# Attention row maxima taken two heads at a time from two double banks, and the weighted sum issued in two halves of 256 queries

## The chip, the cores and the metric

The program runs on one core of a Trainium2 chip. The metric is the device time in microseconds of one execution; three runs of the kernel before took 4701.28, 4701.75 and 4704.15 us, median 4701.75.

## The reference, cut to what matters

Four transformer-like layers follow each other on x (2048 tokens, width 256, 16 heads of 16). Five attentions are in them: two of the 2048 tokens on themselves, three of the 2048 tokens on a context of 1601 tokens. Each of them computes

```
scores = einsum('bqhd,bkhd->bhqk', q, k) * 1/sqrt(16)
w = softmax(scores, axis=-1)
out = einsum('bhqk,bkhd->bqhd', w, v)
```

Around the attentions stand layer norms, projections, two feed-forward blocks and a block of experts. The change touches none of those.

## The kernel before, in words

`attention_phase` runs five times, with nk = 2048 keys or 1601 keys. The work is cut into 16 units (NU): a chunk of 512 queries (CH) by a group of 4 heads (HG). Of every unit two things are computed.

The first is the row maximum of the scores, since the softmax subtracts it. Scores are computed with the queries on the partitions: one **piece** is one matmul (L764) of 128 queries by 512 keys of one head into one bank of `mxp`, which has four banks, and one VectorE operation (L882) takes its maximum. The two heads of a pair lie in rows 0 to 63 and 64 to 127 of `qst` and `kst`; e is the half. With 2048 keys a unit has 64 pieces. With 1601 keys it has 48, and 4 shorter ones (L768, L885) for the last 66 keys, each of four matmuls. When a unit's pieces are done, L890 joins their maxima, and after the first pieces of the next unit a **turn** follows: a transpose on TensorE (L753), two VectorE operations (L870, L873), and from SyncE's queue two steps of DMA that put the negated maxima as two further rows into `qst` (L725, L730). `max_stream` writes the order of pieces and turns down; n counts in it.

The second is the attention itself, in **slots** G, one for each 128 keys of each unit: four scores (L781), now with the keys on the partitions, one of each head, in three banks `scores`; four exponentials on ScalarE (L855) into `probs`, which has two buffers; and `weigh` (L792), which adds the weighted sum of the slot before to the bank `acc`: one matmul for each head, of 512 queries, in its own 32 columns of the array. As the data are fp32, the trace has two matmuls for each of them, so 8 in a slot. After a unit's last slot ScalarE copies `acc` out (L842); the first `weigh` of the next unit waits for that.

TensorE's order is written out in lines 804 to 834. First FIRST pieces are taken, with the projection of v (L800) in between: the prologue. Then every slot issues score, two pieces, score, score, the other pieces that are due, score, and then `weigh(G - 1)`. The number of pieces due is spread evenly: PER_UNIT items (65, or 53) over KT slots (16, or 13). Where a score and a neighbouring piece lie in different halves of the rows, they run side by side. The stream of pieces ends before the slots do, since FIRST of them were taken ahead; in the slots of the last unit the scores use the four banks of `mxp` too (`score_bank`).

The waits: a piece waits until the piece four places before it is taken (L750), a score until the exponential three places before it has read its bank (L780), `weigh` until the exponentials of its slot are done (L788), and an exponential until the `weigh` before the last is done with its buffer of `probs` (L852). Each engine does its instructions in the order of the program.

Of the kernel before, what the change touches and what calls it, by code (L numbers as in the profile page):

```python
# [5 lines left out]
F32 = mybir.dt.float32  # L6
# [3 lines left out]
ALU = mybir.AluOpType  # L10
# [640 lines left out]
def max_stream(nk):  # L651

    whole, (_, rest) = piece_keys(nk)
    out, starts, turns = [], [], {}
    for u in range(NU):
        starts.append(len(out))
        pieces = []
        for i in range(HP):
            for qt in range(QT):
                pieces += [("part", u, i, qt, k, e) for k in range(len(whole)) for e in range(HALVES)]  # L660
                if rest and qt == 1:
                    pieces += [("rest", u, i, 0, len(whole), e) for e in range(HALVES)]
        for n, piece in enumerate(pieces):
            out.append(piece)
            if n == TURN_AFTER - 1 and u:
                turns[u - 1] = len(out)
                out.append(("turn", u - 1))
    turns[NU - 1] = len(out)
    out.append(("turn", NU - 1))
    return out, starts, turns  # L670


def attention_phase(nc, m, nk, masked, values, operands):
# [11 lines left out]
    NP = len(whole) + (rest > 0)  # L685
    items = HG * QT
    stream, starts, turns = max_stream(nk)
    LEAD = 16
    FIRST = turns[0] + LEAD - TURN_AFTER
    PER_UNIT = starts[2] - starts[1]  # L690

    with ExitStack() as ctx:
# [8 lines left out]
        mparts = sb("mparts", [items, 2, PARTS, P], F32R)  # L701
        scores = ctx.enter_context(nc.psum_tensor(f"at{m.uid}_scores", [P, 3, CH], F32))
        acc = ctx.enter_context(nc.psum_tensor(f"at{m.uid}_acc", [P, CH], F32))
        mxp = ctx.enter_context(nc.psum_tensor(f"at{m.uid}_mxp", [P, 4, CH], F32))
        LAST = (NU - 1) * HG * KT

        def score_bank(h):

            if h < LAST:
                return scores[:, h % 3, :]  # L710
            return mxp[:, (h - LAST) % 7, :] if (h - LAST) % 7 < 4 else scores[:, (h - LAST) % 7 - 4, :]

        def score_user_before(h):

# [29 lines left out]

        @block.tensor
        def _(pe):
            def take_piece(n):

                what, u, *at = stream[n]
                pe.wait_ge(s_mt.sem, s_mt.at(n - 3))  # L750
                if what == "turn":
                    pe.wait_ge(s_nm.sem, s_nm.at(u + 1))
                    last = pe.transpose(mxp[0:items, n % 4, 0:P], mmax[:, u % 2, :, :].rearrange("p e n -> p (e n)"),  # L753
                                        m.ident[:, :])
                else:
                    i, qt, part, e = at
                    c, g = divmod(u, NG)
                    rows = slice(HALF_ROWS * e, HALF_ROWS * e + MAX_ROW)
# [3 lines left out]
                    if what == "part":  # L762
                        key, width = whole[part]
                        last = pe.matmul(mxp[:, n % 4, 0:width], qst[rows, u % QRING, i, qt * P:(qt + 1) * P],  # L764
                                         kst[rows, g, i, key:key + width], start=True, stop=True)
                    else:
                        for t in range(QT):
                            last = pe.matmul(mxp[:, n % 4, t * rest:(t + 1) * rest],  # L768
                                             qst[rows, u % QRING, i, t * P:(t + 1) * P],
                                             kst[rows, g, i, rest_key:nk], start=True, stop=True)  # L770
# [12 lines left out]

            def weigh(G):
                U, s = divmod(G, KT)
                g = U % NG
                r = tile_rows(nk, s)
                pe.wait_ge(s_p.sem, s_p.at(HG * (G + 1)))  # L788
                if s == 0:
                    pe.wait_ge(s_acc.sem, s_acc.at(U))  # L790
# [12 lines left out]

            pe.wait_ge(s_init.sem, s_init.at(NCONST))
            t = 0
            for n in range(FIRST):
                take_piece(n)
                if n % 3 == 2 and t < KT:
                    project_v(t)
                    t += 1  # L810
            assert t == KT
            pe.wait_ge(s_tk.sem, s_tk.at(KT))
            if vb is not None:
                pe.wait_ge(s_vb.sem, s_vb.at(KT))
            pe.wait_ge(s_ones.sem, s_ones.at(1))
            n, h = FIRST, 0
            for G in range(NU * KT):
                U, s = divmod(G, KT)
                end = min(FIRST + (G + 1) * PER_UNIT // KT, len(stream))
                if s == 0:  # L820
                    pe.wait_ge(s_mi.sem, s_mi.at(32 * (U + 1)))
                odd = 1
                if n < end and stream[n][0] != "turn":
                    odd = 1 - stream[n][-1]
                for j, pieces in ((odd, 2), (1 - odd, 0), (2 + odd, end), (3 - odd, 0)):
                    score(U, s, j, h).then_inc(s_st.sem, 1)
                    order.append(j)
                    h += 1
                    for _ in range(min(pieces, end - n)):
                        take_piece(n)  # L830
                        n += 1
                if G:
                    weigh(G - 1)
            weigh(NU * KT - 1)


        @block.scalar
# [25 lines left out]
        def _(dve):  # L863
            for n in range(len(stream)):
                what, u, *at = stream[n]
                if what == "turn":
                    dve.wait_ge(s_mx.sem, s_mx.at(n + 1))
                    if u > 1:
                        dve.wait_ge(s_mo.sem, s_mo.at(16 * (u - 1)))
                    nc.vector.tensor_scalar(mparts[:, u % 2, 0, :], mxp[0:items, n % 4, 0:P], -1.0, None, ALU.mult  # L870
                                            ).then_inc(s_m1.sem, 1)
                    dve.wait_ge(s_m1.sem, s_m1.at(u + 1))
                    nc.vector.scalar_tensor_tensor(out=mparts[:, u % 2, 1, :], in0=mxp[0:items, n % 4, 0:P], scalar=-1.0,  # L873
                                                   in1=mparts[:, u % 2, 0, :].bitcast(F32), op0=ALU.mult,
                                                   op1=ALU.subtract).then_inc(s_mt.sem, 1)
                    continue
                i, qt, part, e = at
                if n == starts[u]:
                    dve.wait_ge(s_nm.sem, s_nm.at(u - 1))
                dve.wait_ge(s_mx.sem, s_mx.at(n + 1))  # L880
                if what == "part":
                    nc.vector.reduce_max(mpart[:, u % 2, e, i * QT + qt, part:part + 1], mxp[:, n % 4, 0:whole[part][1]],  # L882
                                         AX).then_inc(s_mt.sem, 1)
                else:
                    nc.vector.reduce_max(mpart[:, u % 2, e, i * QT:(i + 1) * QT, part],  # L885
                                         mxp[:, n % 4, 0:QT * rest].rearrange("p (t n) -> p t n", n=rest),
                                         AX).then_inc(s_mt.sem, 1)
                if n + 1 == (starts + [turns[NU - 1]])[u + 1]:
                    dve.wait_ge(s_mt.sem, s_mt.at(n + 1))
# [1044 lines left out]
```

## Time and profile before

| | |
|---|---|
| runs, us | 4701.28, 4701.75, 4704.15 (median 4701.75) |
| profiled execution, us | 4704.45, of which the span is 4702.6 |
| mean granted TensorE clock | 0.946 of 2.4 GHz |
| TensorE matmul busy | 4271.7 us (91%), 24152 instructions |
| VectorE busy | 3455.5 us (73%), 6168 instructions |
| ScalarE busy | 2813.6 us (60%), 5356 instructions |
| L882, maxima | 4352 operations, 2706.6 us busy |
| L792, weighted sum | 9088 matmuls, 1214.4 us busy |

Busy times of one group are the union of its instructions, each measured from its start to its end. Matmuls overlap, and so do neighbouring VectorE operations by a little; the time from one start to the next says what one costs in a row of them. "Idle before" is what an engine waited ahead of an instruction, with the instruction that released it; PEld is TensorE's weight load.

### The profile page before, as it was taken

Reading aid. Unit: us, or ns where it says so; the run is one execution under the profiler, and the core shown is the slowest. Engines: PE = TensorE matmul, PEld = TensorE weight load, DVE = VectorE, ACT = ScalarE, POOL = GpSimd, SP = SyncE. Lnnn points to the kernel's source line nnn. Section 1 sums busy time; section 2 is a strip of 40 time slices with the busy share of each in tenths; the row PEclk is TensorE's granted clock in tenths of the full one; section 3 lists DMA queues with packets and bytes.
Section 4 is the critical chain, followed back from the end, with each engine's and each line's share of the span. In section 5 each row is a group of like instructions: output and inputs, shape, how many; then the busy total and the mean of one; then the engine's idle time right before and its main releaser. Section 6 shows DMA issues by size and latency. Waiting matters only on the chain. (4 is left out here: it accounts for less than half of the span.)

```text
span 4702.6 us, 64190 instructions
## 1 busy us (share of the span) xinstructions
PE 4271.7 (91%) x24152; PEld 2081.8 (44%) x24152; DVE 3455.5 (73%) x6168; ACT 2813.6 (60%) x5356; POOL 244.8 (5%) x190
## 2 busy tenths in 40 slices
PE   5799999879999896999988999869999986999998
PEld 2333333434444473444444478723333343444447
DVE  4799999569999556999942224569999954999954
ACT  2377777627777642777752224317777761777764
POOL 2000000100000121000010000110000012000012
PEclk8799999979999997999998989979999996999999
DMA  5500000150000005000000010160000006000001
GB/s 162 94 12 12 8 12 9 37 110 12 16 12 12 22 25 105 16 12 12 12 11 30 0 36 1 37 113 12 8 12 12 9 28 120 12 12 12 15 5 38
DMA packets 80695, 145.03 MB, mean 31 GB/s; under 512 B 16721, under 2 KB 34706, under 8 KB 77983
## 3 DMA queue, kind: packets, MB, share of 16 engines
q1 hardware_dynamic: 72084, 121.49, 10.1%
q10 hardware_dynamic: 8302, 19.44, 2.7%
q8 instruction: 191, 3.13, 0.3%
q14 instruction: 118, 0.97, 0.1%
HBM read 96.61 MB, written 44.27 MB: 30 GB/s over the span
## 5 line engine op out<-in xcount | busy, mean ns | idle before, releaser
L882 DVE TENSOR_REDUCE at_mpart<-at_mxp 128x1 f32<-128x512 f32 x4352 | 2706.6, 682 | 232.1 <-PE at_mxp L764 218.9
L855 ACT ACTIVATE at_probs<-at_scores 128x512 f32<-128x512 f32 (+1 forms) x4377 | 2278.1, 607 | 613.3 <-PE at_scores L781 611.8
L781 PE MATMUL at_scores<-qst,kst 64*128 64x512 f32 (+1 forms) x4377 | 1594.9, 449 | 46.4 <-ACT at_probs L855 10.2
L764 PE MATMUL at_mxp<-kst,qst 62*128 62x512 f32 x4352 | 1372.2, 438 | 93.3 <-PEq L470 85.6
L781 PEld LDWEIGHTS at_scores<-qst,kst 64*128 64x128 f32 (+1 forms) x4377 | 717.7, 184 | 1379.1 <-ACT at_probs L855 1277.6
L792 PE MATMUL at_acc<-at_probs,at_vst 128*32 128x512 f32 (+1 forms) x9088 | 1214.4, 606 | 22.1 <-ACT at_probs L855 17.6
L764 PEld LDWEIGHTS at_mxp<-kst,qst 62*128 62x128 f32 x4352 | 723.2, 190 | 252.1 <-issue 96.7
L792 PEld LDWEIGHTS at_acc<-at_probs,at_vst 128*32 128x32 f32 (+1 forms) x9088 | 179.1, 108 | 327.0 <-ACT at_probs L855 220.1
L519 PE MATMUL pj_ps<-attn,w 128*128 128x512 f32 x256 | 126.4, 640 | 50.7 <-DVE attn L550 47.2
L1023 DVE RECIPROCAL op_rd<-op_po 128x16 f32<-128x16 f32 x80 | 18.7, 233 | 206.8 <-PE op_po L976 206.6
L1691 DVE TENSOR_TENSOR ex_hid_low<-ctxT,ex_hid_high 128x512 fp32r<-128x512 f32 x56 | 38.7, 691 | 139.6 <-ACT ex_hid_high L1626 139.6
L389 POOL TENSOR_SCALAR nm_xn<-x_sb,x_mean_var,nm_rstd 128x256 f32<-128x256 f32 x32 | 41.9, 1317 | 1870.3 <-DVE nm_rstd L370 1870.3
L1187 DVE TENSOR_TENSOR ff_hid_low<-ff_hid,ff_hid_high 128x512 fp32r<-128x512 f32 x64 | 47.5, 745 | 102.6 <-ACT ff_hid_high L1174 102.6
L610 ACT CAST pj_parts<-attn 128x512 fp32r<-128x512 f32 (+1 forms) x48 | 27.9, 587 | 158.3 <-issue 65.1
L1622 ACT ACTIVATE ctxT<-ex_pu,mod 128x512 f32<-128x512 f32 x56 | 38.5, 688 | 140.0 <-PE ex_pu L1585 121.7
L847 ACT COPY at_vst<-at_scores 128x256 f32<-128x256 f32 (+1 forms) x71 | 26.5, 373 | 154.1 <-PE at_scores L800 154.1
L1327 DVE TENSOR_REDUCE ev_mx<-ev_ps 128x1 f32<-128x1601 f32 x16 | 29.2, 1825 | 120.2 <-PE ev_ps L1278 120.2
L580 DVE TENSOR_TENSOR pj_parts<-attn,pj_parts 128x512 fp32r<-128x512 f32 (+1 forms) x48 | 30.9, 645 | 108.6 <-ACT pj_parts L610 108.4
L1167 ACT ACTIVATE ff_hid<-ff_pu,mod 128x512 f32<-128x512 f32 x64 | 44.2, 690 | 103.8 <-PE ff_pu L1126 103.8
L1278 PE MATMUL ev_ps<-k2T,q2T 128*128 128x512 f32 (+1 forms) x256 | 100.8, 550 | 4.6 <-ACT ev_probs L1353 3.8
L519 PEld LDWEIGHTS pj_ps<-attn,w 128*128 128x128 f32 x256 | 52.0, 207 | 116.0 <-issue 61.8
L1353 ACT ACTIVATE ev_probs<-ev_ps,ev_nb 128x1601 f32<-128x1601 f32 x16 | 25.5, 1597 | 121.9 <-DVE ev_nb L1329 121.9
(221 smaller groups left out, 3876.8 us busy)
## 6 DMA issues: line engine op xcount, KB each, us to landing
qst<-q_parts SPq DMA_DIRECT2D x450, 64.0 KB, 2.3
q_parts<-pj_parts SPq DMA_DIRECT2D x40, 512.0 KB, 6.2
k_parts<-pj_parts SPq DMA_DIRECT2D x34, 512.0 KB, 4.8
kst<-k_parts ACTq DMA_DIRECT2D x36, 200.1 KB, 12.1
kst<-k_parts SPq DMA_DIRECT2D x36, 200.1 KB, 11.4
kst<-k_parts ACTq DMA_DIRECT2D x24, 256.0 KB, 15.3
kst<-k_parts SPq DMA_DIRECT2D x24, 256.0 KB, 14.7
qst<-m_scratch SPq DMA_DIRECT2D x160, 8.0 KB
```

The source lines that it names most:

```text
L389: nc.gpsimd.tensor_scalar(xn[:, t, :], m.x[:, t, :], m.x_mean_var[:, t, 0:1], rstd[:, t:t + 1], ALU.subtract, ALU.mult).then_inc(s_np.sem, 1)
L519: last = pe.matmul(ps[:, i % 4, 0:n], w[k], x[k], start=(k == 0), stop=(k == KD - 1))
L764: last = pe.matmul(mxp[:, n % 4, 0:width], qst[rows, u % QRING, i, qt * P:(qt + 1) * P], kst[rows, g, i, key:key + width], start=True, sto ...
L781: return pe.matmul(score_bank(h)[0:r, :], kst[rows, U % NG, j // 2, s * P:s * P + r], qst[rows, U % QRING, j // 2, :], start=True, stop=True)
L792: last = pe.matmul(acc[32 * j:32 * j + 2 * DH, :], vst[0:r, s, g * HG + j, :], probs[0:r, G % 2, j, :], start=(s == 0), stop=(s == KT - 1))
L855: nc.scalar.activation(probs[0:r, G % 2, order[h], :], score_bank(h)[0:r, :], ACT.Exp, scale=1.0 / DH ** 0.5).then_inc(s_p.sem, 1)
L882: nc.vector.reduce_max(mpart[:, u % 2, e, i * QT + qt, part:part + 1], mxp[:, n % 4, 0:whole[part][1]], AX).then_inc(s_mt.sem, 1)
L1167: nc.scalar.activation(hid[:, i % RG, :], pu[:, i % RU, :], ACT.Gelu, bias=cols(m.mod, b1_col + f)).then_inc(s_g.sem, 1)
L1187: nc.vector.tensor_tensor(hr[1][:, i % RG, :], hid[:, i % RG, :], hr[0][:, i % RG, :].bitcast(F32), ALU.subtract).then_inc(s_hl.sem, 1)
L1278: last = pe.matmul(ps[:, b, 0:n], qT[:, k, t * P:(t + 1) * P], kT[:, k, b * CH:b * CH + n], start=(k == 0), stop=(k == KD - 1))
L1622: nc.scalar.activation(hid[:, :], pu[:, i % RU, :], ACT.Silu, bias=cols(m.mod, bias)).then_inc(s_g.sem, 1)
L1691: nc.vector.tensor_tensor(h2[1][:, i % RG, :], hid[:, :], h2[0][:, i % RG, :].bitcast(F32), ALU.subtract).then_inc(s_hl.sem, 1)
```

## The change

The unit of the maxima becomes the pair of heads. `mxp` is two double banks in place of four single ones. `take_pair` issues the matmuls of both halves, and one VectorE operation takes both maxima: 128 x 2 x 512 elements in, 128 x 2 out. A pair waits until the pair two places before it is taken. A unit with 2048 keys has 32 pairs, one with 1601 keys 24 and 2 short ones. FIRST and TURN_AFTER are adapted: the prologue takes 40 items (before 80) or 34 (before 68).

`weigh` gets a second argument, and issues 256 of the 512 queries: half 0 waits as before and stands in the middle of the slot, half 1 at its end. A slot is now: score 1, a pair, score 0, `weigh` half 0, score 3, the other items due, score 2, `weigh` half 1.

```diff
-TURN_AFTER = 3
+TURN_AFTER = 2
...
-                pieces += [("part", u, i, qt, k, e) for k in range(len(whole)) for e in range(HALVES)]
+                pieces += [("part", u, i, qt, k) for k in range(len(whole))]
...
-    LEAD = 16
+    LEAD = 8
...
-        mxp = ctx.enter_context(nc.psum_tensor(f"at{m.uid}_mxp", [P, 4, CH], F32))
+        mxp = ctx.enter_context(nc.psum_tensor(f"at{m.uid}_mxp", [P, 2, HALVES, CH], F32))
...
-                pe.wait_ge(s_mt.sem, s_mt.at(n - 3))
+                pe.wait_ge(s_mt.sem, s_mt.at(n - 1))
...
+                    for t in range(1 if what == "part" else QT):
+                        for e in range(HALVES):
+                            rows = slice(HALF_ROWS * e, HALF_ROWS * e + MAX_ROW)
+                            if what == "part":
+                                key, width = whole[part]
+                                last = pe.matmul(mxp[:, n % 2, e, 0:width], qst[rows, u % QRING, i, qt * P:(qt + 1) * P],
+                                                 kst[rows, g, i, key:key + width], start=True, stop=True)
+                            else:
+                                last = pe.matmul(mxp[:, n % 2, e, t * rest:(t + 1) * rest],
+                                                 qst[rows, u % QRING, i, t * P:(t + 1) * P],
+                                                 kst[rows, g, i, rest_key:nk], start=True, stop=True)
...
-            def weigh(G):
+            def weigh(G, half):
...
+                queries = slice(half * CH // 2, (half + 1) * CH // 2)
+                if half == 0:
+                    pe.wait_ge(s_p.sem, s_p.at(HG * (G + 1)))
+                    if s == 0:
+                        pe.wait_ge(s_acc.sem, s_acc.at(U))
                 for j in range(HG):
-                    last = pe.matmul(acc[32 * j:32 * j + 2 * DH, :], vst[0:r, s, g * HG + j, :],
-                                     probs[0:r, G % 2, j, :], start=(s == 0), stop=(s == KT - 1))
-                last.then_inc(s_av.sem, 1)
+                    last = pe.matmul(acc[32 * j:32 * j + 2 * DH, queries], vst[0:r, s, g * HG + j, :],
+                                     probs[0:r, G % 2, j, queries], start=(s == 0 and half == 0),
+                                     stop=(s == KT - 1 and half == 1))
+                if half == 1:
+                    last.then_inc(s_av.sem, 1)
...
-                if n % 3 == 2 and t < KT:
+                if n % 2 == 1 and t < KT:
...
-                for j, pieces in ((odd, 2), (1 - odd, 0), (2 + odd, end), (3 - odd, 0)):
+                for j, taken in ((1, 1), (0, 0), (3, end), (2, 0)):
...
+                    if G and j == 0:
+                        weigh(G - 1, 0)
                 if G:
-                    weigh(G - 1)
+                    weigh(G - 1, 1)
...
-                    nc.vector.reduce_max(mpart[:, u % 2, e, i * QT + qt, part:part + 1], mxp[:, n % 4, 0:whole[part][1]],
+                    nc.vector.reduce_max(mpart[:, u % 2, :, i * QT + qt, part], mxp[:, n % 2, :, 0:whole[part][1]],
                                          AX).then_inc(s_mt.sem, 1)
```

## Rows read from the trace of the kernel before

**Rows 1.** Windows: busy us and instructions of each engine, granted clock, DMA share, GB/s
```profile
300.00:400.00 100.00, 98.61 (x604) 38.10 (x598) 93.75 (x156) 78.16 (x152) 0.00 (x0) 1.00 0.03 10
```
**Rows 2.** Timeline of TensorE, one slot: start us, us, engine, line, instruction
```profile
402.49 0.50 PE L781 MATMUL at_scores<-qst,kst 64*128 64x512 f32 x1
...
402.83 0.40 PE L781 MATMUL at_scores<-qst,kst 64*128 64x512 f32 x1
...
403.74 0.49 PE L781 MATMUL at_scores<-qst,kst 64*128 64x512 f32 x1
404.16 1.07 PE L792 MATMUL at_acc<-at_probs,at_vst 128*32 128x512 f32 x8
...
404.62 0.61 PE L792 MATMUL at_acc<-at_probs,at_vst 128*32 128x512 f32 x4
...
405.16 0.50 PE L781 MATMUL at_scores<-qst,kst 64*128 64x512 f32 x1
```
**Rows 3.** Timeline of ScalarE and VectorE in the same slot
```profile
403.09 0.60 ACT L855 ACTIVATE at_probs<-at_scores 128x512 f32<-128x512 f32 x1 [0.60 <-PE at_scores L781]
...
403.09 2.07 ACT L855 ACTIVATE at_probs<-at_scores 128x512 f32<-128x512 f32 x4 [0.60 <-PE at_scores L781]
...
403.06 2.48 DVE L882 TENSOR_REDUCE at_mpart<-at_mxp 128x1 f32<-128x512 f32 x4 [0.18 <-PE at_mxp L764]
```
**Rows 4.** Timeline of TensorE: a v projection (L800); a slot without pieces
```profile
170.72 1.13 PE L800 MATMUL at_scores<-v_weights,attn 128*128 128x256 f32 x4
...
852.68 0.40 PE L781 MATMUL at_mxp<-qst,kst 64*128 64x512 f32 x2
...
853.00 1.07 PE L792 MATMUL at_acc<-at_probs,at_vst 128*32 128x512 f32 x8
```
**Rows 5.** Page, costliest groups: count, busy us, mean ns, idle before
```profile
L882 DVE TENSOR_REDUCE at_mpart<-at_mxp 128x1 f32<-128x512 f32 x4352 | 2706.6, 682 | 232.1 <-PE at_mxp L764 218.9
...
L885 DVE TENSOR_REDUCE at_mpart<-at_mxp 128x4 f32<-128x264 f32 x192 | 77.8, 426 | 26.8 <-PE at_mxp L768 26.8
...
L1327 DVE TENSOR_REDUCE ev_mx<-ev_ps 128x1 f32<-128x1601 f32 x16 | 29.2, 1825 | 120.2 <-PE ev_ps L1278 120.2
```
**Rows 6.** Timeline of TensorE, the slot with a turn
```profile
499.15 0.49 PE L781 MATMUL at_scores<-qst,kst 64*128 64x512 f32 x1
499.57 0.28 PE L753 MATMUL at_mxp<-ident_sb,at_mmax 128*16 128x128 f32 x1
499.78 0.50 PE L764 MATMUL at_mxp<-kst,qst 62*128 62x512 f32 x1
...
501.81 0.50 PE L781 MATMUL at_scores<-qst,kst 64*128 64x512 f32 x1
```
**Rows 7.** Timeline of TensorE, a slot with five items
```profile
504.48 0.50 PE L781 MATMUL at_scores<-qst,kst 64*128 64x512 f32 x1
...
507.46 0.50 PE L781 MATMUL at_scores<-qst,kst 64*128 64x512 f32 x1
```
**Rows 8.** Timeline of ScalarE where a unit's sum is copied out
```profile
510.25 0.59 ACT L842 COPY attn<-at_acc 128x512 f32<-128x512 f32 x1
```
**Rows 9.** Timeline of TensorE, a short piece (66 keys)
```profile
1161.15 0.53 PE L768 MATMUL at_mxp<-kst,qst 62*128 62x66 f32 x4
```
**Rows 10.** Instructions of L764 and L781, attention one, then two: ns min/median/max, first and last start
```profile
L764 PE MATMUL at_mxp<-kst,qst x1024: 386/398/792, 155.4 to 840.8; 62*128 62x512 f32 x171
...
L781 PE MATMUL at_scores<-qst,kst x987: 386/492/792, 204.5 to 882.4; 64*128 64x512 f32 x198
...
L764 PE MATMUL at_mxp<-kst,qst x768: 386/396/792, 997.6 to 1555.8; 62*128 62x512 f32 x192
...
L781 PE MATMUL at_scores<-qst,kst x801: 383/474/792, 1039.7 to 1591.0; 64*128 64x512 f32 x148, 64*65 64x512 f32 x13
```
**Rows 11.** Timeline of TensorE in a last unit, in its steady stretch
```profile
871.22 1.06 PE L792 MATMUL at_acc<-at_probs,at_vst 128*32 128x512 f32 x8 [0.23 <-ACT at_probs L855]
...
873.18 1.06 PE L792 MATMUL at_acc<-at_probs,at_vst 128*32 128x512 f32 x8 [0.23 <-ACT at_probs L855]
```

More of the change, by code:

```diff
@@ L659, in max_stream @@
             for qt in range(QT):
-                pieces += [("part", u, i, qt, k, e) for k in range(len(whole)) for e in range(HALVES)]
+                pieces += [("part", u, i, qt, k) for k in range(len(whole))]
                 if rest and qt == 1:
-                    pieces += [("rest", u, i, 0, len(whole), e) for e in range(HALVES)]
+                    pieces += [("rest", u, i, 0, len(whole))]
         for n, piece in enumerate(pieces):
@@ L710, in score_bank @@
                 return scores[:, h % 3, :]
-            return mxp[:, (h - LAST) % 7, :] if (h - LAST) % 7 < 4 else scores[:, (h - LAST) % 7 - 4, :]
+            return mxp[:, (h - LAST) % 7 // 2, (h - LAST) % 7 % 2, :] if (h - LAST) % 7 < 4 else scores[:, (h - LAST) % 7 - 4, :]
         def score_user_before(h):
@@ L746, in _, with take_pair @@
         def _(pe):
-            def take_piece(n):
+            def take_pair(n):
                 what, u, *at = stream[n]
-                pe.wait_ge(s_mt.sem, s_mt.at(n - 3))
+                pe.wait_ge(s_mt.sem, s_mt.at(n - 1))
                 if what == "turn":
                     pe.wait_ge(s_nm.sem, s_nm.at(u + 1))
-                    last = pe.transpose(mxp[0:items, n % 4, 0:P], mmax[:, u % 2, :, :].rearrange("p e n -> p (e n)"),
-                                        m.ident[:, :])
+                    last = pe.transpose(mxp[0:items, n % 2, 0, 0:P],
+                                        mmax[:, u % 2, :, :].rearrange("p e n -> p (e n)"), m.ident[:, :])
                 else:
-                    i, qt, part, e = at
+                    i, qt, part = at
                     c, g = divmod(u, NG)
-                    rows = slice(HALF_ROWS * e, HALF_ROWS * e + MAX_ROW)
                     if n == starts[u]:
@@ L761, in take_piece @@
                         pe.wait_ge(s_k[g // 2].sem, s_k[g // 2].at(KLOAD))
[L762 to L770, printed above, removed]
+                    for t in range(1 if what == "part" else QT):
[9 more added lines that the diff above has]
+                                                 kst[rows, g, i, rest_key:nk], start=True, stop=True)
                 last.then_inc(s_mx.sem, 1)
@@ L821, in _ @@
                     pe.wait_ge(s_mi.sem, s_mi.at(32 * (U + 1)))
-                odd = 1
-                if n < end and stream[n][0] != "turn":
-                    odd = 1 - stream[n][-1]
-                for j, pieces in ((odd, 2), (1 - odd, 0), (2 + odd, end), (3 - odd, 0)):
+                for j, taken in ((1, 1), (0, 0), (3, end), (2, 0)):
                     score(U, s, j, h).then_inc(s_st.sem, 1)
@@ L828, in _ @@
                     h += 1
-                    for _ in range(min(pieces, end - n)):
-                        take_piece(n)
+                    for _ in range(min(taken, end - n)):
+                        take_pair(n)
                         n += 1
+                    if G and j == 0:
+                        weigh(G - 1, 0)
                 if G:
-                    weigh(G - 1)
-            weigh(NU * KT - 1)
+                    weigh(G - 1, 1)
+            for half in range(2):
+                weigh(NU * KT - 1, half)
         @block.scalar
@@ L869, in _ @@
                         dve.wait_ge(s_mo.sem, s_mo.at(16 * (u - 1)))
-                    nc.vector.tensor_scalar(mparts[:, u % 2, 0, :], mxp[0:items, n % 4, 0:P], -1.0, None, ALU.mult
+                    nc.vector.tensor_scalar(mparts[:, u % 2, 0, :], mxp[0:items, n % 2, 0, 0:P], -1.0, None, ALU.mult
                                             ).then_inc(s_m1.sem, 1)
                     dve.wait_ge(s_m1.sem, s_m1.at(u + 1))
-                    nc.vector.scalar_tensor_tensor(out=mparts[:, u % 2, 1, :], in0=mxp[0:items, n % 4, 0:P], scalar=-1.0,
+                    nc.vector.scalar_tensor_tensor(out=mparts[:, u % 2, 1, :], in0=mxp[0:items, n % 2, 0, 0:P], scalar=-1.0,
                                                    in1=mparts[:, u % 2, 0, :].bitcast(F32), op0=ALU.mult,
@@ L876, in _ @@
                     continue
-                i, qt, part, e = at
+                i, qt, part = at
                 if n == starts[u]:
```

9 lines of the change are left out of this document (3 added, 6 removed).

## The prediction

> **What bounds the kernel now.** I read the windows first. In a stretch inside an attention [rows 1] TensorE is busy 98.6 of 100 us at full granted clock, VectorE 93.8, ScalarE 78.2. A matmul that is issued counts as busy to its modelled end, so these shares name no bound. The timeline of one slot does [rows 2, 3]. Score 1 starts at 402.49; its exponential starts at 403.09 (0.60 later) and takes 0.60; the fourth score needs the first one's bank and starts at 403.74, 0.05 after that; the weighted sum starts at 404.16 (0.42), its second group of four at 404.62 (0.46), the next slot at 405.16 (0.54). The sum is 2.67 us, the whole slot: a loop TensorE, ScalarE, TensorE. The loose end is between the third score with the last pieces and 403.74, where TensorE streams little. VectorE waits 0.18 in each slot [rows 3], so it is close behind but not the bound.
>
> How much of the program is that? In the first attention the slots with pieces run from 204.5 to 840.8 [rows 10]: 960 items (of 1040, 80 are taken ahead) at 65 for 16 slots are 236.3 slots, 2.69 us each, 43.1 for a unit of 16. In the second they run from 1039.7 to 1555.8: 191.3 slots, 2.70 each, 35.1 for a unit of 13. There are two attentions of the first kind and three of the second: 1047 slots.
>
> **The new slot, step by step.** The middle of the slot now gets half a weighted sum in the place of the wait. I need four distances:
> - First pair of side-by-side matmuls to second: 0.34 (402.49 to 402.83) [rows 2].
> - Second pair to the weighted sum behind it: 0.32 (852.68 to 853.00) [rows 4], where a slot without pieces does just that.
> - First group of four to second: 0.46 with 512 queries. With 256 I take 0.24. Bounds: 0.23, the half, and 0.46, no gain at all. The nearest row has fp32 matmuls of 256 columns: four in 1.13 [rows 4], of which the last takes about 0.38 and the three distances about 0.25 each.
> - Second group to the next score: 0.54 less the 0.21 of streaming that is gone (half of 0.43, the group without its start-up), 0.33.
>
> Half a slot is 0.34 + 0.32 + 0.24 + 0.33 = 1.23, the slot 2.47. With the 0.46 as it is, it would be 3.3; if the two additional hand-overs between matmul shapes (about 0.11 each way) cost nothing, 2.25. I take 2.47, because all four come from rows of the same instructions.
>
> Here a page speaks against the change. Each entry and exit of the weighted sum goes from 64-row matmuls to 128x32 ones. The row shows it: 0.54 at the exit against 0.46 inside. The Trainium skill says in "TensorEngine Tiling (Array Packing)", Key Properties, that changing the tiling mode drains TensorE. It gives no price. By that rule halving doubles the drains, and the rows say about 0.2 us a slot; the trace agrees.
>
> Does anything in the new slot wait? Times from its start:
> - Exponentials: 1 at 0.60, 2 at 1.09 (spacing 0.49) [rows 3]. Score 3 starts at 1.23, so exponential 3 at 1.83, 4 at 2.32, done 2.92. Score 2, at 1.57, needs exponential 1, done 1.20: free. The next half 0 is due at 2.47 + 0.66 = 3.13 and needs exponential 4: free by 0.15.
> - VectorE. For one operation over 1024 elements: from 512 to 1601 elements duration grows from 682 to 1825 ns [rows 5], 1.05 ns an element, so 1.22 us; neighbours overlap by 0.08 (2.48 for four) [rows 3], so 1.14 apart. The short one (426 ns for 264 elements) [rows 5] lies on the same line, so neither several outputs nor several banks cost. Bounds: 1.14, and 1.36 for two single ones without overlap. At 1.14 two are 2.28 a slot, under 2.47: VectorE still waits. Its saving (2.40 to 2.28) buys nothing by itself. It would decide from 1.235 on.
> - Double banks. Pair A's maximum starts at 0.80 and ends at 2.02, pair B's starts at 2.04 and ends at 3.26, 0.79 of the next slot, where that bank is wanted at 1.23: free.
>
> So a plain slot falls from 2.67 to 2.47.
>
> **What the coarser pieces cost once per unit.**
> - Turn: before, it hid in the slot's wait (score 499.15, transpose 0.42 later, next 0.21 later, the next slot at 501.81, 2.66 as always) [rows 6]. Now it takes pair B's place behind score 3; score 2 comes at 1.86 alone, the sum 0.42 behind: +0.39.
> - The slot with three items (before: five items, 2.98 against 2.67) [rows 7]. The third wants the double bank that pair A's maximum holds until 2.07. It starts then and not at 1.57; score 2 at 2.41, half 1 at 2.74, next slot 3.31: +0.84. With 1601 keys the third item is a short pair, whose weights-bound matmuls (0.53 for four) [rows 9] add about 0.25: +1.1. The unit's other short pair: +0.4.
> - Copy of `acc`: ScalarE does it after exponential 4, 0.48 after that one's start, 2.80 to 3.39 (0.59) [rows 8]. Before, the sum that waits for it stood at the slot's end. Now half 0 is due at 3.13 and starts at 3.47: +0.34.
>
> 2048 keys: 16 x 2.47 + 0.39 + 0.84 + 0.34 = 41.1 against 43.1: 2.0 a unit, 14.8 units, -29.6. 1601 keys: 13 x 2.47 + 0.39 + 1.1 + 0.4 + 0.34 = 34.3 against 35.1: 0.7 a unit, 14.7 units, -10.7.
>
> **Prologue.** VectorE bounds it: 80 pieces in 204.5 - 155.4 = 49.1 us [rows 10], 0.60 each. Then 38 x 1.14 in place of 77 x 0.60, and 0.3 more to fill: -2.5 each. The projections stand between more maxima than before, but TensorE needs about 2.0 us for two pairs (0.34 each, and hand-overs) and a projection (1.13) [rows 4], VectorE 2.28.
>
> **Last unit.** Its slots have no pieces and last 1.96 (871.22 to 873.18) [rows 11], ScalarE's four exponentials. There the old order issued all four scores of a slot ahead of the waiting sum. Now scores 3 and 2 are queued behind half 0, which waits for exponential 4 of the slot before. Loop: 0.07, half a sum and exit 0.57, to the exponential 0.60, to the fourth 0.49, its end 0.61: 2.34. +0.38 for 15 or 12 slots: +5.6 and +4.5.
>
> **Sum.** 2048 keys: -29.6 - 2.5 + 5.6 = -26.5, twice: -53. 1601 keys: -10.7 - 2.5 + 4.5 = -8.7, three times: -26. Together -79. The profiled execution took 4704.45 (span 4702.6), 2.7 above the median of the runs, so -79 gives 4625 beside it and 4623 beside the median.
>
> **Rivals.**
> 1. VectorE becomes the bound, and it is slower. Its place is the two-bank maximum; it decides from 1.235 us apart and is slower than before from about 1.3. At the bound of 1.36: 32 x 1.36 + 0.9 = 44.4 a unit (+1.3), with 1601 keys 35.2 (+0.1), prologues +5 each, last units as above: about +91, 4793. For it: no row has a VectorE operation of 2 outputs over two banks, and VectorE is only 7% from the bound. Against: 1601 elements in one go lie on the line.
> 2. The hand-overs cost less. If the once-a-unit stalls are half as large (the third item or the copy finds slack that I don't see), 1.5 to 2.2 us a unit halve over 74 units: about -70 more, 4553. If TensorE's hand-overs overlap too, VectorE bounds at 2.28 and it goes under 4500. For it: before, the turn was hidden whole. Against: now TensorE is the bound, and nothing hides its own waits.
> 3. The gain is given back: each half costs 0.03 to 0.05 more than I take (start of 8 matmuls, waits of the sequencer). A slot of 2.54 is 1047 x 0.07 = 73 us back, 4696; one of 2.57 gives 4728: no difference or slightly slower. The same if half 0 still waits for exponential 4 (its slack is 0.15).
> 4. The pair's second matmul and score 0 don't run side by side: 0.24 more in each half, slot 2.95, near 5000. Against: score and piece start together at 402.49 and 402.83 [rows 2].
>
> **How the numbers follow.** Forecast 0.66, its own range 4590 to 4660 (0.03 a slot either way); rival 2 0.14; rival 3 0.11, split between no change and slower; rival 1 0.07; rival 4 0.02. The range that leaves out 2 in 10 is 4560 to 4700. A measurement tells 0.2% (9 us) from none. Faster 0.83, same 0.06, slower 0.11.
>
> **What would show it.** The slot: weighted-sum groups 1.23 apart, slots of 2.47, no TensorE wait for a bank before score 2, and VectorE waiting about 0.1 before each maximum. L882's mean at 1.22 us (1.36 or gapless VectorE means rival 1). A slot of about 3.3 and one of 2.9 in each unit, and half 0 waiting for L842 about 75 times. Last units at 2.34 a slot. The forecast is wrong if the groups of a half are 0.3 or more apart, if half 0 waits for exponentials in plain slots, or if last units stay at 1.96.

## The result, and the profile after

The changed kernel took 4587.19 us (median of 4, 4582.22 to 4591.17) against 4702.25 for the one before: ratio 0.9754, 95% interval 0.9737 to 0.9771. It is 115 us faster, where 79 were forecast (4623). That is inside the whole range, 4560 to 4700, and 3 us below the forecast's own range, 4590 to 4660. The profiled execution took 4584.73 us, span 4582.9, 119.7 less than before.

A window of the changed kernel, to set beside [rows 1] (busy us of TensorE, weight loads, VectorE, ScalarE, GpSimd, then granted clock, DMA share, GB/s):

```profile
300.00:400.00 100.00, 99.29 (x941) 36.73 (x937) 96.07 (x87) 86.19 (x159) 0.00 (x0) 1.00 0.04 10
```

ScalarE does 159 operations where it did 152, and its share rises from 78 to 86: the slots come faster, and the four exponentials of a slot overlap less than before (2.27 us for the four, before 2.07). VectorE has 87 operations in place of 156 and still is busier. Only the slot's timeline says why it is faster. TensorE in a plain slot, to set beside [rows 2]:

```profile
300.03 0.49 PE L782 MATMUL at_scores<-qst,kst 64*128 64x512 f32 x1
300.04 0.72 PE L766 MATMUL at_mxp<-kst,qst 62*128 62x512 f32 x2
300.38 0.40 PE L782 MATMUL at_scores<-qst,kst 64*128 64x512 f32 x1
300.70 0.64 PE L796 MATMUL at_acc<-at_probs,at_vst 128*32 128x256 f32 x8
301.27 0.50 PE L782 MATMUL at_scores<-qst,kst 64*128 64x512 f32 x1
...
301.62 0.40 PE L782 MATMUL at_scores<-qst,kst 64*128 64x512 f32 x1
301.94 0.64 PE L796 MATMUL at_acc<-at_probs,at_vst 128*32 128x256 f32 x8
302.51 0.49 PE L782 MATMUL at_scores<-qst,kst 64*128 64x512 f32 x1
```

Read the starts: 0.35 to the second pair of matmuls, 0.32 to the half sum, 0.57 for it and its exit: 1.24, and the same again. The slot is 2.48 (before 2.67; forecast 2.47). No line has an idle time in brackets: the last score, 2, at 301.62 no longer waits for an exponential. ScalarE in the same slot, to set beside [rows 3], and the pair's maximum on the page, beside [rows 5] (count, busy, mean ns, idle before):

```profile
300.62 2.27 ACT L861 ACTIVATE at_probs<-at_scores 128x512 f32<-128x512 f32 x4 [0.21 <-PE at_scores L782]
```
```profile
L888 DVE TENSOR_REDUCE at_mpart<-at_mxp 128x2 f32<-128x1024 f32 x2176 | 2634.2, 1225 | 204.5 <-PE at_mxp L766 186.9
```

1225 ns: VectorE's cost over two banks is the one forecast from the line through 512 and 1601 elements (1.22). VectorE's own row in that stretch shows no gap:

```profile
297.09 9.89 DVE L888 TENSOR_REDUCE at_mpart<-at_mxp 128x2 f32<-128x1024 f32 x8
```

The prediction named such a row as a sign of its rival 1. It is not one here: the maxima start 1.22 to 1.25 apart, at TensorE's pace of half a slot, and where VectorE does hold the others up it starts one every 1.13 or 1.14. A maximum that comes just in time leaves neither an idle time nor an overlap. The run with halved maxima, below, decides it.

Where the attentions' time went, from the first score, the first and last piece and the last copy of `acc` in each trace (us; beside it the forecast). The second column, the slots with pieces, is called the main stage below, and the third the end:

| attention | prologue | slots with pieces | the rest, to the end | forecast of the three |
|---|---|---|---|---|
| 1 (2048) | 49.1 to 45.3 | 636.3 to 608.9 | 45.8 to 48.6 | -2.5, -29.6, +5.6 |
| 2 (1601) | 42.1 to 38.7 | 516.1 to 500.5 | 39.6 to 41.7 | -2.5, -10.7, +4.5 |
| 3 (1601) | 40.9 to 39.0 | 515.5 to 501.5 | 39.6 to 41.7 | as 2 |
| 4 (2048) | 48.8 to 45.3 | 636.4 to 609.4 | 45.8 to 48.7 | as 1 |
| 5 (1601) | 54.2 to 38.7 | 515.7 to 501.8 | 39.6 to 41.7 | as 2 |
| sum | -28.1 (forecast -12.5) | -97.9 (-91) | +12.0 (+25) | |

The last 5.9 of the 119.7 lie outside the attentions. What is outside takes 1437.1 and 1436.9 us in the two traces of the kernel before, 1431.2 and 1429.8 in the two of the changed one, and 1430 to 1442 in all the later ones, though the code there is the same in all. Why is open.

The first and last starts for the first two attentions, beside [rows 10]:

```profile
L766 PE MATMUL at_mxp<-kst,qst x1024: 386/492/793, 152.7 to 806.9; 62*128 62x512 f32 x171
...
L782 PE MATMUL at_scores<-qst,kst x987: 387/492/793, 198.0 to 852.2; 64*128 64x512 f32 x198
...
L766 PE MATMUL at_mxp<-kst,qst x768: 386/492/794, 968.6 to 1507.8; 62*128 62x512 f32 x192
...
L782 PE MATMUL at_scores<-qst,kst x801: 386/491/792, 1007.3 to 1545.0; 64*128 64x512 f32 x148, 64*65 64x512 f32 x13
```

### The profile page after: what moved, and what is told of

Read it like the earlier page. It is cut to its first block and busy times, and to the rows that moved or that the text cites. A ratio compares the mean times of both kernels' runs of the same rounds, so it can differ in the third digit from the quotient of the medians.

```text
span 4582.9 us, 80094 instructions
## 1 busy us (share of the span) xinstructions
PE 4154.3 (91%) x33240; PEld 1971.3 (43%) x33240; DVE 3385.6 (74%) x3896; ACT 2935.3 (64%) x5356; POOL 245.5 (5%) x190
## 5 line engine op out<-in xcount | busy, mean ns | idle before, releaser
L888 DVE TENSOR_REDUCE at_mpart<-at_mxp 128x2 f32<-128x1024 f32 x2176 | 2634.2, 1225 | 204.5 <-PE at_mxp L766 186.9
L861 ACT ACTIVATE at_probs<-at_scores 128x512 f32<-128x512 f32 (+1 forms) x4377 | 2393.0, 596 | 414.5 <-PE at_scores L782 323.2
L782 PE MATMUL at_scores<-qst,kst 64*128 64x512 f32 (+1 forms) x4377 | 1650.6, 452 | 2.6 <-ACT at_probs L861 2.6
L766 PE MATMUL at_mxp<-kst,qst 62*128 62x512 f32 x4352 | 1545.0, 455 | 116.7 <-PEq L470 85.0
L796 PE MATMUL at_acc<-at_probs,at_vst 128*32 128x256 f32 (+1 forms) x18176 | 1454.8, 392 | 36.6 <-ACT attn L848 22.6
L782 PEld LDWEIGHTS at_scores<-qst,kst 64*128 64x128 f32 (+1 forms) x4377 | 661.4, 184 | 916.1 <-ACT at_probs L861 826.7
L796 PEld LDWEIGHTS at_acc<-at_probs,at_vst 128*32 128x32 f32 (+1 forms) x18176 | 360.6, 108 | 838.6 <-issue 445.6
L766 PEld LDWEIGHTS at_mxp<-kst,qst 62*128 62x128 f32 x4352 | 615.8, 188 | 187.4 <-issue 110.1
L1697 DVE TENSOR_TENSOR ex_hid_low<-ctxT,ex_hid_high 128x512 fp32r<-128x512 f32 x56 | 38.7, 691 | 139.5 <-ACT ex_hid_high L1632 139.5
```

Of the source, the lines that this page charges most:

```text
L766: last = pe.matmul(mxp[:, n % 2, e, 0:width], qst[rows, u % QRING, i, qt * P:(qt + 1) * P], kst[rows, g, i, key:key + width], start=True, ...
L796: last = pe.matmul(acc[32 * j:32 * j + 2 * DH, queries], vst[0:r, s, g * HG + j, :], probs[0:r, G % 2, j, queries], start=(s == 0 and half ...
L861: nc.scalar.activation(probs[0:r, G % 2, order[h], :], score_bank(h)[0:r, :], ACT.Exp, scale=1.0 / DH ** 0.5).then_inc(s_p.sem, 1)
L888: nc.vector.reduce_max(mpart[:, u % 2, :, i * QT + qt, part], mxp[:, n % 2, :, 0:whole[part][1]], AX).then_inc(s_mt.sem, 1)
```

## The experiments

**The maxima in pairs alone.**

`weigh_whole` is the old `weigh`: all 512 queries at once.

```diff
-                    if G and j == 0:
-                        weigh(G - 1, 0)
                 if G:
-                    weigh(G - 1, 1)
+                    weigh_whole(G - 1)
...
```

> The maxima by pairs as in the changed kernel, the weighted sum whole and at the slot's end as before. Theory (the slot is bound by the loop score, exponential, score, weighted sum, and the gain is the half sum put into its wait): plain slots stay at 2.67 us; the coarser pairs only cost, about 1 us a unit at the slot with three items; prologues 3 us shorter. About 4745, slower than before (4720 to 4770). Rival (the gain comes from VectorE's fewer, longer operations): plain slots near 2.5, 4640 or less.

Measured: 4755.82, ratio 1.0109 (1.0078 to 1.0141), so about 1% slower than before. Its plain slot (TensorE):

```profile
303.16 0.50 PE L782 MATMUL at_scores<-qst,kst 64*128 64x512 f32 x1
...
304.40 0.50 PE L782 MATMUL at_scores<-qst,kst 64*128 64x512 f32 x1
304.83 1.07 PE L810 MATMUL at_acc<-at_probs,at_vst 128*32 128x512 f32 x8
305.83 0.50 PE L782 MATMUL at_scores<-qst,kst 64*128 64x512 f32 x1
```

It is the old slot within 0.01: 2.67, the last score 1.24 in, the sum 0.43 behind. The main stages take 647.0 and 528.2 us in attentions 1 and 2 (before 636.3 and 516.1), the slot with three items 3.71. Half as many operations on VectorE brought nothing to the slot. The rival falls. The total says less than the slots do: the five ends take 26 us more than before, and in the four long ones (51.8 and 46.7 us, before 45.8 and 39.6) the granted clock was low, 0.57 from 850 to 870 us in the first.

**The halves alone**, on the kernel before, with four single banks and one maximum for each.

```diff
+                    if G and len(order) % 4 == 2:
+                        weigh(G - 1, 0)
                 if G:
-                    weigh(G - 1)
+                    weigh(G - 1, 1)
...
```

> The kernel before with four single banks and one maximum for each, and only the weighted sum in two halves. Theory: plain slots 2.48 as in the changed kernel, since VectorE's four maxima take 2.40; the slot with five items loses 0.3 and not 0.8, since a piece may run ahead by four; about 4565 (4550 to 4580), faster than the changed kernel but for the prologues. Rival (the merged maximum makes the gain): 4690 or more.

Measured: 4590.44, ratio 0.9763 (0.9732 to 0.9793): all of the gain. TensorE's plain slot:

```profile
300.64 0.50 PE L781 MATMUL at_scores<-qst,kst 64*128 64x512 f32 x1
...
301.88 0.50 PE L781 MATMUL at_scores<-qst,kst 64*128 64x512 f32 x1
...
302.56 0.64 PE L795 MATMUL at_acc<-at_probs,at_vst 128*32 128x256 f32 x8
303.12 0.50 PE L781 MATMUL at_scores<-qst,kst 64*128 64x512 f32 x1
```

2.48 again, and the main stages are shorter than with pairs (600.4 and 495.1 against 608.9 and 500.5). The total was expected at 4565 (4550 to 4580) and missed by 25; 17 of that are prologues, 48.7, 42.4 and 48.7 us with 1601 keys where about 41 were assumed. The run on the prologue below takes that up.

**Both halves at the slot's end.**

```diff
-                    if G and j == 0:
-                        weigh(G - 1, 0)
                 if G:
+                    weigh(G - 1, 0)
                     weigh(G - 1, 1)
```

> The changed kernel with both halves of the weighted sum one behind the other at the slot's end. Theory: the loop is back and four short groups take 0.06 more than two long ones: plain slots 2.73, about 65 above the run with pairs only, 4810. Rival (halving itself makes the sum cheaper, or overlaps its ends): the same as pairs only or lower.

Measured: 4748.33, ratio 1.0096 (1.007 to 1.0122), the same as pairs alone, where 4810 was expected. The loop is back, as the theory said; but four short groups cost no more than two long ones, as the rival said. I had priced them 0.06 too high:

```profile
304.44 0.49 PE L782 MATMUL at_scores<-qst,kst 64*128 64x512 f32 x1
...
306.11 1.07 PE L796 MATMUL at_acc<-at_probs,at_vst 128*32 128x256 f32 x16
307.11 0.50 PE L782 MATMUL at_scores<-qst,kst 64*128 64x512 f32 x1
```

Sixteen matmuls of 256 queries take 1.00 from start to next score, as eight of 512 do. So halving costs nothing in itself. The changed slot spends 1.14 on the two halves (0.57 each) and enters the sum twice: against one visit that is 0.14 more for groups and exit and 0.11 for the entry, where 0.11 each was forecast. Halving alone brings nothing; the middle position makes the gain, if the piece put there is small enough, as the next run shows.

**The whole sum in the middle.**

```diff
                     if G and j == 0:
-                        weigh(G - 1, 0)
-                if G:
-                    weigh(G - 1, 1)
+                        weigh_whole(G - 1)
```

> The changed kernel with the whole weighted sum in the middle of the slot, behind score 0. Theory: one hand-over less, but a second loop decides: exponential 4 of the slot before, whole sum 1.0, score 3, exponentials 3 and 4: 0.07 + 1.0 + 0.54 + 0.49 + 0.6 = 2.70 a slot, 4740 to 4790. Rival (only the streaming and the hand-overs of TensorE count): 2.28, VectorE's bound, about 4400.

Measured: 4834.79, ratio 1.0281 (1.0254 to 1.0309). TensorE and ScalarE:

```profile
306.22 0.49 PE L782 MATMUL at_scores<-qst,kst 64*128 64x512 f32 x1
...
307.40 0.49 PE L782 MATMUL at_scores<-qst,kst 64*128 64x512 f32 x1
307.89 1.06 PE L810 MATMUL at_acc<-at_probs,at_vst 128*32 128x512 f32 x8
308.89 0.49 PE L782 MATMUL at_scores<-qst,kst 64*128 64x512 f32 x1
```
```profile
306.75 2.07 ACT L870 ACTIVATE at_probs<-at_scores 128x512 f32<-128x512 f32 x4 [0.60 <-PE at_scores L782]
```

The loop is closed as expected: score 3 at 306.22, its exponential 0.53 later, the fourth 0.49 behind it and 0.60 long, the sum at 307.89, 1.00 to the next score 3. The sum is 2.67, forecast 2.70. The mechanism held and the total was 45 above the expected range (4740 to 4790). The ends of the five attentions, which I had left as they were, take 52 us more together than in the changed kernel. About 40 of them are this same loop, which holds the slots without pieces at 2.66 where the changed kernel's take 2.24 (57.7 against 48.6 in the first attention). The other 12 are in two ends in which TensorE's clock was low for a while; seven slots of the second end (58.0) take 3.83, and there it was granted 0.50:

```profile
1620.00:1635.00 15.00, 12.01 (x52) 2.81 (x48) 0.00 (x0) 7.93 (x17) 0.00 (x0) 0.50 0.00 0
```

One hand-over less is worth nothing where the sum waits for an exponential that its own predecessor held up. Half a sum leaves this second loop at 2.24, as the last units of the changed kernel show, under TensorE's own 2.48.

**The last unit with the whole sum behind all four scores.**

```diff
-                    if G and j == 0:
+                    if G and j == 0 and U < NU - 1:
                         weigh(G - 1, 0)
-                if G:
+                if G and U < NU - 1:
                     weigh(G - 1, 1)
+                elif G:
+                    weigh_whole(G - 1)
...
```

> The changed kernel, but in the slots of the last unit the weighted sum is whole and stands behind all four scores, as before. Theory (there half 0, waiting for exponential 4, keeps scores 3 and 2 from being issued ahead): those slots fall from 2.24 to 1.96, 4 us for each attention with 2048 keys and 3 with 1601, about 17 below the changed kernel. Rival (the last unit is slower for another reason, such as the hand-overs alone): slots stay above 2.1.

Measured: 4568.1, ratio 0.9717 (0.9695 to 0.9739), 19 below the changed kernel where 17 were expected; ends of 44.3 and 38.0 us, 20 less over the five. First the changed kernel's last unit (TensorE), then this one's, beside [rows 11]:

```profile
831.42 0.64 PE L796 MATMUL at_acc<-at_probs,at_vst 128*32 128x256 f32 x8 [0.17 <-ACT at_probs L861]
831.99 0.50 PE L782 MATMUL at_scores<-qst,kst 64*128 64x512 f32 x2
...
833.66 0.64 PE L796 MATMUL at_acc<-at_probs,at_vst 128*32 128x256 f32 x8 [0.17 <-ACT at_probs L861]
```
```profile
835.39 1.06 PE L810 MATMUL at_acc<-at_probs,at_vst 128*32 128x512 f32 x8 [0.23 <-ACT at_probs L874]
...
837.35 1.06 PE L810 MATMUL at_acc<-at_probs,at_vst 128*32 128x512 f32 x8 [0.23 <-ACT at_probs L874]
```

In the first, half 0 waits for an exponential and the scores at 831.99 stand behind it: 2.24 a slot. In the second all four are issued ahead: 1.96, ScalarE's pace.

**The third item behind half 1.**

```diff
-                for j, taken in ((1, 1), (0, 0), (3, end), (2, 0)):
+                for j, taken in ((1, 1), (0, 0), (3, 1), (2, 0)):
...
+                while n < end:
+                    take_pair(n)
+                    n += 1
```

> The changed kernel, but the third item of a slot is issued behind the second half of the weighted sum and not before score 2. Theory (it waits for the double bank until 2.07 us into the slot, with score 2 and half 1 queued behind it): the slot of 3.29 falls to 2.81, since at 2.48 the bank has long been free; 75 of them, 36 us below the changed kernel. Rival (the third item costs its own work and not a wait): no change.

Measured: 4583.15, ratio 0.9751 (0.9725 to 0.9777): no difference to the changed kernel's 0.9754, where 36 us less were expected. A miss. First the slot in the changed kernel, then here (TensorE):

```profile
279.08 0.50 PE L782 MATMUL at_scores<-qst,kst 64*128 64x512 f32 x1
...
280.33 1.31 PE L766 MATMUL at_mxp<-kst,qst 62*128 62x512 f32 x4
...
282.36 0.50 PE L782 MATMUL at_scores<-qst,kst 64*128 64x512 f32 x1
```
```profile
280.24 0.50 PE L782 MATMUL at_scores<-qst,kst 64*128 64x512 f32 x1
...
282.72 0.50 PE L766 MATMUL at_mxp<-kst,qst 62*128 62x512 f32 x2
283.06 0.40 PE L782 MATMUL at_scores<-qst,kst 64*128 64x512 f32 x1
283.52 0.50 PE L766 MATMUL at_mxp<-kst,qst 62*128 62x512 f32 x2
...
285.99 0.49 PE L782 MATMUL at_scores<-qst,kst 64*128 64x512 f32 x1
```

The slot did fall from 3.28 to 2.82 (280.24 to score 1 at 283.06), but the next pair comes at 283.52 and not at once, and the next slot takes 2.93 in place of 2.48: the wait moved on. VectorE shows why:

```profile
278.54 9.45 DVE L891 TENSOR_REDUCE at_mpart<-at_mxp 128x2 f32<-128x1024 f32 x8 [1.06 <-PE at_mxp L766]
```

Eight maxima in 9.45 us without a gap: they start 1.22 to 1.25 apart up to the one at 282.24, and 1.13 apart, VectorE's own pace, from there on. Five pairs fall due in two slots and need 5 x 1.14 = 5.7 us, more than two slots of TensorE's work (4.96). For that stretch VectorE is the bound, and moving the third item only moves the wait.

**VectorE's work halved.** The kernel leaves out half of each maximum, which reads 256 of the 512 columns of a bank. So that the exponentials stay finite, their scale is 0.001 of what it was.

```diff
-                    nc.vector.reduce_max(mpart[:, u % 2, :, i * QT + qt, part], mxp[:, n % 2, :, 0:whole[part][1]],
+                    nc.vector.reduce_max(mpart[:, u % 2, :, i * QT + qt, part], mxp[:, n % 2, :, 0:whole[part][1] // 2],
...
-                                         scale=1.0 / DH ** 0.5).then_inc(s_p.sem, 1)
+                                         scale=0.001 / DH ** 0.5).then_inc(s_p.sem, 1)
```

> Leaves work out: each maximum reads only 256 of the 512 columns of both banks, and the exponentials are scaled by 0.001 more so that they stay finite. VectorE needs 0.6 in place of 1.14 us. Theory (TensorE bounds the plain slot): plain slots stay at 2.48 although VectorE is then busy under 1.3 of them; only the slot with three items loses its wait (3.29 to about 2.75) and the prologues, bound by VectorE, shorten by 8 us each; about 4505. Rival (VectorE bounds or its coupling through two double banks costs something in each slot): plain slots fall to 2.3 or less, 4400 or less.

Measured: 4517.8. A window and TensorE's plain slot:

```profile
300.00:400.00 100.00, 99.47 (x947) 37.27 (x951) 56.24 (x89) 86.30 (x160) 0.00 (x0) 1.00 0.04 11
```
```profile
302.33 0.49 PE L782 MATMUL at_scores<-qst,kst 64*128 64x512 f32 x1
...
304.81 0.49 PE L782 MATMUL at_scores<-qst,kst 64*128 64x512 f32 x1
```

VectorE's share falls from 96 to 56 of 100 us, ScalarE's stays (86.30), and so does the plain slot at 2.48: it is TensorE's. The slot with three items is 2.75 and the one behind it 2.48: there VectorE's length was the whole wait. Of the 69 us that the trace is shorter about 37 are in the main stages, where this slot is, and the others in the prologues, 6 to 8 each. 4505 had been expected.

**Both edits.** The last unit whole and the third item last, together:

> Both of the two edits: the last unit with the whole sum behind the scores, the third item behind half 1. Theory: the two add, about 53 below the changed kernel. Rival (they only move waits): less than 30 below.

Measured: 4563.43, ratio 0.9709 (0.9687 to 0.973), 24 below the changed kernel where 53 were expected: the last unit's gain and little else, since the third item brought nothing.

**The prologue.** Here I changed one line of the kernel before:

```diff
-                if n % 3 == 2 and t < KT:
+                if n % 4 == 3 and t < KT:
```

> The kernel before, with a projection of v after every fourth piece of the prologue and not after every third, which is the mix that the changed kernel has there (two pairs, a projection). Theory A (the changed kernel's shorter prologues come in part from this mix: after it TensorE was granted full clock early in each of them, while before it some ran at half clock to the end of the projections, 49 to 54 us in place of 41 to 42 with 1601 keys): all five prologues at full clock, 49, 41, 41, 49, 41 us; slots unchanged; 5 to 15 below before. Theory B (they come from the merged maximum alone, and the clock is chance): one or more prologues still at 45 us or more with 1601 keys.

Measured: 4686.9, ratio 0.9968 (0.9956 to 0.9981), 12 to 15 below the kernel before, within what was expected. Prologues 47.9, 40.4, 41.0, 47.9, 40.4. The kernel before, run once more for its profile:

> The kernel before, once more, for the prologues in its profile. If the half clock there is chance, another of the five (or none) is long; if it hangs on the program alone, it is the fifth again, 54 us.

Measured: 4703.73, prologues 49.1, 42.9, 43.8, 50.2, 48.6 (first profile: 49.1, 42.1, 40.9, 48.8, 54.2). The fifth is again among the long ones, by less, and the five add up to the same, 234.7 against 235.1. Windows in the fifth prologue of the first profile of the kernel before, and of the one with the changed line:

```profile
3960.00:3980.00 20.00, 20.00 (x46) 10.68 (x45) 11.61 (x20) 2.24 (x6) 4.67 (x7) 0.50 0.65 81
```
```profile
3946.00:3966.00 20.00, 19.39 (x73) 10.60 (x71) 18.75 (x32) 2.98 (x8) 8.09 (x9) 0.92 1.02 121
```

At a granted clock of 0.50 (1.2 GHz) TensorE is busy throughout and VectorE only 11.6 of 20 us; at 0.92 VectorE is busy 18.75. How long the clock stays low at the start varies between executions of one program with three pieces to a projection. In the eight traces of kernels with pairs and whole maxima (24 prologues with 1601 keys) none was longer than 40.1, and in the two with a projection after every fourth piece (6) none longer than 41.1. In the three traces with a projection after every third piece, six of nine are longer than 42.5. That the mix keeps the clock up is shown by these counts only; why is open.

This run also splits the prologues' gain. It has the changed kernel's mix with single maxima, and its five prologues take 17.5 us less than before; the merged maxima take off another 10.6 (2.6, 1.7, 2.0, 2.6, 1.7).

**The version to which all of it points:** single banks, halves, the last unit whole, a projection after every fourth piece. Beside it the changed kernel again, on the same chip.

```diff
-                if n % 3 == 2 and t < KT:
+                if n % 4 == 3 and t < KT:
...
+                    if G and len(order) % 4 == 2 and U < NU - 1:
+                        weigh(G - 1, 0)
-                if G:
-                    weigh(G - 1)
-            weigh(NU * KT - 1)
+                if G and U < NU - 1:
+                    weigh(G - 1, 1)
+                elif G:
+                    weigh_whole(G - 1)
+            weigh_whole(NU * KT - 1)
```

> Four single banks and single maxima as before; the weighted sum in two halves, but whole and behind the scores in the last unit; a projection after every fourth piece. Theory (the halves make the gain, the pairs only cost at the slot with three items): main stages 600 and 496 as in the run with halves only, ends 44 and 38, prologues 49 and 41: about 4545, 40 below the changed kernel. Rival (the pairs bring something that the halves alone lack): 4575 or more.

> The changed kernel, unchanged, to stand beside the others on the same chip. Every theory: 4580 to 4592, prologues of 45, 39, 39, 45, 39 us if the clock there is no chance.

Measured: 4548.47, ratio 0.9678 (0.9663 to 0.9692), against 4588.94, ratio 0.9761 (0.9747 to 0.9776), for the changed kernel: 40 us apart, as expected. Main stages of 601.0 and 496.9, ends of 44.9 and 38.7, prologues of 47.9 and 40.4 (the first two attentions). Against the changed kernel's trace beside it the main stages take 34.5 us less, the ends 18.0 less, and the prologues, without the merged maxima, 9.6 more. Its window:

```profile
300.00:400.00 100.00, 99.45 (x954) 36.94 (x950) 99.18 (x167) 86.92 (x162) 0.00 (x0) 1.00 0.04 10
```

VectorE is now at 99.18, next to TensorE: four single maxima take 2.40 of 2.48 us. Finer pieces with four places ahead carry the uneven slot better than the pairs, although they cost VectorE more: in the run with the halves alone the slot with five items takes 2.71, where the changed kernel's slot with three takes 3.29.

## Why the prediction was right, and where its sizes were off

- **The bound before** (a loop of score, exponential, score, weighted sum): right. Pairs alone leave the slot at 2.67, halves alone bring it to 2.48.
- **The plain slot, 2.47**: 2.48, on both bank layouts. The four distances were 0.34 to 0.35, 0.32, 0.24 and 0.33. TensorE sets it: with VectorE's work halved it stays, and ScalarE waits 0.21 in each slot. The sum takes 1.00 in one visit, whole or as halves, and 1.14 in two (0.57 each), with the entry, 0.11, paid twice besides. The Trainium skill says in "TensorEngine Tiling (Array Packing)", Key Properties, that changing the tiling mode drains TensorE. These figures agree with it, but no run here tells a drain from other costs of the switch.
- **Once a unit**, with 2048 keys: turn +0.39 (score 1 at 273.75, the next at 276.61, so 2.86); three items +0.84 forecast, +0.81 measured (3.29); copy of `acc` +0.34 forecast, +0.33 measured. What waited for the copy (L848: us, times), 75 times, as forecast:

```profile
  PE at_acc L796: 22.6, 75
```

  But the reason that I gave for the three items, the place behind score 3, was incomplete: it is VectorE's backlog, so the edit meant to avoid it failed.
- **With 1601 keys** the unit came to 34.0 and not 34.3. The short pair costs +0.20 where I had +0.4, and in the slot with three items +0.90 where I had +1.1: I had let its matmuls run one behind the other in full, when the two halves overlap (from 1177.71 the eight matmuls of one start in pairs, within 0.36 us). 11 us over three attentions. With 2048 keys the main stages fell 5 us less than forecast: 473 slots of 2.48 and not 2.47.
- **Last unit**: mechanism right, 2.24 and not 2.34 a slot. Of its terms, score 3 to its exponential is 0.53, and I took the 0.60 of score 1; exponential to sum is 0.05 (0.07). The 0.60 goes with the first score of a slot, the 0.53 with the third, whether ScalarE was idle long before or not: 0.53 in the run with the whole sum in the middle, behind 0.60 of idle time, and 0.59 from score 1 at 300.03 behind 0.21. These terms, 0.10 a slot, make 6 to 7 of the 13 us missing in the ends. The rest is a term that the prediction left out: three slots between the last piece and the last unit, which have no pieces either. Before, the old loop held them at 2.66; now they take 2.24 or 2.25, 1.3 us less for each attention. It also is why the run with the whole last unit has an end of 44.3 where the kernel before has 45.8. The starts of two such slots, before and after:

```profile
847.01 0.73 PE L781 MATMUL at_scores<-qst,kst 64*128 64x512 f32 x3
...
849.67 0.73 PE L781 MATMUL at_scores<-qst,kst 64*128 64x512 f32 x3
```
```profile
813.48 0.69 PE L782 MATMUL at_scores<-qst,kst 64*128 64x512 f32 x2
...
815.73 0.68 PE L782 MATMUL at_scores<-qst,kst 64*128 64x512 f32 x2
```

- **Prologue**: the forecast of 2.5 each was for VectorE's part alone, and that part is 2.1 on average, as the run with every fourth piece shows. The prediction gave the other mix of maxima and projections no effect, because it reckoned TensorE at full clock; the prologues lost 3.8, 3.4, 1.9, 3.5 and 15.5. I had the fifth's 54.2 us in the trace and took the first two for typical. 12 of the 16 us missing here are that one, at half clock in the profiled execution before; but in the second trace of that kernel the prologues add up to as much.

Forecast -79, measured -119.7 between the profiles: slots and short pairs 7, ends 13, prologues 16, outside the attentions 6 (each rounded; 41 in all). All four went the same way; only inside the first do two errors offset each other, 11 us more and 5 less.

Rival 1 (VectorE the bound and slower) fell with 1225 ns and the halved maxima. Rival 2 asked for half the stalls of a unit; they came to 1.53 and 1.82 us where 1.57 and 2.23 were forecast, so it fell too, though the time lies between its 4553 and the forecast. Rival 3 fell with the slot of 2.48: the fourth exponential ends at 302.89 and the half that needs it starts at 303.18, a slack of 0.29 where I had 0.15. Rival 4 fell: a piece and score 0 still run side by side, in a slot of 2.48.

## What to carry to other kernels

Where two engines wait for each other in a loop, measure the loop's own terms in one timeline, and look for a piece of independent work to put into the wait; an engine with a high share of busy time next to it may be made faster without any effect on that loop. The piece must be small enough not to close a second loop through what it waits for itself: half of the sum did it, the whole did not. In the stretches where there is no wait to fill, keep the old order, and run the two parts of a change alone before keeping both: here one part made the gain and the other lost some of it (34.5 us in the main stages, against 9.6 gained in the prologues).

## What the runs showed of the hardware that was not expected

- Groups of four fp32 matmuls of 256 columns in their own 32 columns each follow each other at 0.24 once and at about 0.215 afterwards (both halves at the slot's end, 306.11 to 306.79); sixteen of them take no longer than eight of 512 (1.00).
- Taking two banks in one maximum costs 1225 ns against 2 x 682 for single ones; from start to start, where one follows the other at once, it is 1.14 against 1.20, so only 5% are saved.
- At the start of an attention TensorE's granted clock stayed at 0.50 for up to 34 us in one execution (3946 to 3980, the kernel before) and for 21 in another of the same program, with about 6 to 13 us of effect on a prologue.
